# A graph network's opening stage: seven turned blocks leave PSUM in two copies, projection weights prepared earlier, bias added between the gates

## The chip, the cores and the metric

The kernel runs on one core of one Trainium2 chip. The metric is the device time of one launch in microseconds (us); lower is better.

## The reference

Four graph layers run one after the other on 6250 nodes of 256 features and 106250 edges sorted by target node. Each layer's output is added to its input and the sum is layer-normalised. Only the first layer, an attention layer, matters here:

```python
x_lin = (x @ W).reshape(N, H, C)                      # 6250 x 4 x 64
a_src = jnp.einsum('nhc,hc->nh', x_lin, att_src)
a_dst = jnp.einsum('nhc,hc->nh', x_lin, att_dst)
alpha = jax.nn.leaky_relu(a_src[src] + a_dst[dst], 0.2)
...
out = jax.ops.segment_sum(x_lin[src] * alpha_n[:, :, None], dst, num_segments=N)
return out.reshape(N, H * C) + bias
...
x = _layernorm(x + _L0_gnn_ref(x, edge_index, W, att_src, att_dst, bias))
```

## The kernel before

The kernel is a row of stages, each a block in which the five engines have their own instruction lists and wait for each other through semaphores; a stage starts when every engine has finished the one before. The opening stage, `lay_out_and_project`, is the only one that the change touches. It does two jobs at once, and the next stage, `aggregate_attention`, gathers by edge what both leave behind.

**Layout job.** The 106250 edges form 831 tiles of 128, and with the block boundaries 879 steps, padded to 885. GpSimd (POOL) gathers the edges of the steps into SBUF, steps on partitions (7 chunks of 128 steps, `CHUNKS`). VectorE (DVE) makes eight arrays of them (`arr`, `NARR` = 8: source rows, places, weights, starts, follows, ends, tile rows, relation rows) and counts each with `table_ok`. TensorE (PE) turns each array, seven 128x128 transposes (`table` on PE, L300), and ScalarE (ACT) copies them out of the PSUM tile `p_tr`, which has two banks (`table` on ACT, L364), counting `saved`. Then seven gates follow (`gate`, L307): DVE makes two diagonals of a chunk (`diagonals`), PE multiplies them with ones (L316), and DVE copies the result out (L501). After the seventh DVE spreads the gates over heads (L509 to L515).

**Projection job.** `Projection` multiplies 49 blocks of 128 nodes with the weights. For block n: PE turns x (`turn`, L632), ACT copies it to SBUF (`copy`, L653), PE multiplies (`multiply`, L641), ACT evacuates the product (`evacuate`, L666 and L669), and after every seven blocks SyncE (SP) stores them (`store`, L619). The stored rows use two buffers, so that block 21 can be evacuated only when the second store has landed (semaphore `put`, in `evacuate`). DVE prepares the weight matrix `wx` once (`prepare`, L673 to L690) and signals `ready`. DVE adds the bias to x in seven pieces of seven blocks (L516 to L522), each after its blocks were turned, since the projection needs x without the bias; then `split` (L698 to L702) cuts the scores into three bf16 parts.

**Order.** The helper `in_order` sets the order on PE and ACT alike: 16 projections; then eight times a table and a projection; then seven times a gate and two projections; then the remaining projections. Here `project(n)` turns block n and multiplies block n - 2.

Of the kernel before, what the change touches and what calls it, by code (L numbers as in the profile page):

```python
# [105 lines left out]
def lay_out_and_project(nc, sem, g, src, dst, etype, weight, x, W0, att_src, att_dst, bias):  # L106
# [3 lines left out]
    tab = nc.dram_tensor("edge_table", [TILES + 1, W], I32).ap()  # L110
    wtab = nc.dram_tensor("weight_table", [TILES + 1, P], FP32).ap()
    full = (TILES - 1) * P
    TURNS = 2
    NARR = 8
    PART = CHUNKS * P
    with Memory(nc) as sb:
# [37 lines left out]
        wraps = sb.sb("w_wraps", [P, 1], FP32)  # L154
        on_first = sb.sb("w_on_first", [P, 1], FP32)
        bias_sb = sb.sb("p0_bias", [P, DIM], FP32)
        p_tr = sb.ps("w_p_tr", [P, TURNS, 512])
        p_t = sb.ps("p0_pt", [P, 4, 512])
        p_first = p_t[:, 2:4, :].rearrange("p b c -> p (b c)")
        pr = Projection(nc, sem, sb, g, "p0", W0, att_src, att_dst, slots=4, y_slots=2,  # L160
# [34 lines left out]
        with nc.Block() as block:  # L195
# [41 lines left out]
            @block.sync  # L237
            def _(sp):
                sp.dma_start(first_i[:, :], dst.rearrange("(a n) -> a n", a=1)[:, 0:EDGES:P],
                             allow_slow_non_contiguous=True)\  # L240
                    .then_inc(first_in, 16)
                for to, a in ((0, src), (P, etype), (2 * P + 1, dst)):
                    sp.dma_start(tab[0:TILES - 1, to:to + P],
                                 a[0:full].rearrange("(t e) -> t e", e=P)).then_inc(tabbed, 16)
                    sp.dma_start(tab[TILES - 1:TILES, to:to + TAIL],
                                 a[full:EDGES].rearrange("(t e) -> t e", t=1)).then_inc(tabbed, 16)

                sp.dma_start(tab[1:TILES, 2 * P:2 * P + 1],
                             dst[P - 1:full].rearrange("(t e) -> t e", e=1)[0:full - P + 1:P, :],
                             allow_slow_non_contiguous=True)\  # L250
                    .then_inc(tabbed, 16)
                sp.dma_start(wtab[0:TILES - 1, :],
                             weight[0:full, 0].rearrange("(t e) -> t e", e=P)).then_inc(tabbed, 16)
                sp.dma_start(wtab[TILES - 1:TILES, 0:TAIL],
                             weight[full:EDGES, 0].rearrange("(t e) -> t e", t=1))\
                    .then_inc(tabbed, 16)
                sp.wait_ge(filled, 3)
                sp.dma_start(tab[TILES - 1:TILES, TAIL:P], fill_i[:, 0:P - TAIL]).then_inc(tabbed, 16)
                sp.dma_start(tab[TILES - 1:TILES, P + TAIL:2 * P], fill_i[:, 0:P - TAIL])\
                    .then_inc(tabbed, 16)  # L260
                sp.dma_start(tab[TILES - 1:TILES, 2 * P + 1 + TAIL:W],
                             fill_i[:, 2 * P:3 * P - TAIL]).then_inc(tabbed, 16)
                sp.dma_start(wtab[TILES - 1:TILES, TAIL:P], fill_f[:, 0:P - TAIL])\
                    .then_inc(tabbed, 16)
                sp.dma_start(tab[TILES:TILES + 1, 0:2 * P], fill_i[:, 0:2 * P]).then_inc(tabbed, 16)
                sp.dma_start(tab[TILES:TILES + 1, 2 * P:W], fill_i[:, 2 * P:3 * P + 1])\
                    .then_inc(tabbed, 16)
                sp.dma_start(tab[0:1, 2 * P:2 * P + 1], fill_i[:, 3 * P + 2:3 * P + 3])\
                    .then_inc(tabbed, 16)
                sp.dma_start(wtab[TILES:TILES + 1, :], fill_f[:, P:2 * P]).then_inc(tabbed, 16)  # L270
                sp.dma_start(bias_sb[:, :], bias.partition_broadcast(P)).then_inc(bias_in, 16)

                pr.store(sp, 0)
                sp.wait_ge(rows_read, 1)
                whole = (CHUNKS - 1) * P
                sp.dma_start(tile_i[:, 0:CHUNKS - 1, :],
                             tab[0:whole, 0:2 * P].rearrange("(c p) e -> p c e", p=P))\
                    .then_inc(tile_in, 16)
                sp.dma_start(tile_i[0:TILES - whole, CHUNKS - 1, :], tab[whole:TILES, 0:2 * P])\
                    .then_inc(tile_in, 16)  # L280
                sp.wait_ge(marked, 2)
                for h in range(HEADS):
                    sp.dma_start(g.marks[:, h, :].rearrange("(c p) e -> p c e", p=P), mrow[:, :, :])\
                        .then_inc(stored, 16)
                sp.dma_start(g.places.rearrange("(c p) e -> p c e", p=P), dlb[:, :, :])\
                    .then_inc(stored, 16)
                for c in range(1, GROUPS):
                    pr.store(sp, c)
                    if c == GROUPS - 2:
                        sp.wait_ge(saved, NARR * CHUNKS)  # L290
                        sp.dma_start(g.rel_rows[:, :], rel_kept[:, :]).then_inc(stored, 16)
                sp.wait_ge(stored, 16 * (HEADS + 2))
                pr.stored(sp)

            @block.tensor
            def _(pe):

                def table(a):

                    pe.wait_ge(table_ok, a + 1)  # L300
                    for c in range(CHUNKS):
                        n = a * CHUNKS + c
                        if n >= TURNS:
                            pe.wait_ge(saved, n - TURNS + 1)
                        nc.tensor.transpose(p_tr[:, n % TURNS, 0:P], arr[:, a, c, :], g.ident[:, :])\
                            .then_inc(turned, 1)

                def gate(c):

                    pe.wait_ge(gate_diag, 2 * c + 2)  # L310
                    if c == 0:
                        pe.wait_ge(saved, NARR * CHUNKS)
                    if c >= 2:
                        pe.wait_ge(gate_saved, c - 1)
                    for i in range(2):
                        last = nc.tensor.matmul(p_tr[:, c % 2, i * P:(i + 1) * P], ones[:, :],  # L316
                                                diags[:, c % 2, i, :], start=True, stop=True)
                    last.then_inc(gate_turned, 1)
# [43 lines left out]
            @block.scalar  # L362
            def _(act):
                def table(a):  # L364
                    for c in range(CHUNKS):
                        z = min((c + 1) * P, TILES if a >= 6 else STEPP)
                        n = a * CHUNKS + c
                        act.wait_ge(turned, n + 1)
                        act.activation(OUTS[a][:, c * P:z], p_tr[:, n % TURNS, 0:z - c * P],
                                       ACT.Copy).then_inc(saved, 1)  # L370

                def gate(c):
                    pass

                def project(n):
                    if n < BLOCKS:
                        pr.copy(act, n)
                    if n >= 2:
                        pr.evacuate(act, n - 2)

                act.wait_ge(first_in, 16)
                pr.load_weights(act)
                for c in range(GROUPS):
                    z = min((c + 1) * GROUP, BLOCKS - 1)
                    act.dma_start(g.X[:, c * GROUP:z, :],
                                  x[c * GROUP * P:z * P, :].rearrange("(b p) d -> p b d", p=P))\
                        .then_inc(x_in[c], 16)
                act.wait_ge(cleared, 1)
                act.dma_start(g.X[0:LAST, BLOCKS - 1, :], x[(BLOCKS - 1) * P:NODES, :])\
                    .then_inc(x_in[GROUPS - 1], 16)  # L390
                act.wait_ge(pr.ready, 1)
                in_order(table, gate, project)

            @block.vector
            def _(dve):
# [8 lines left out]
                for n, a in enumerate(range(0, TILES, 512)):  # L404
# [5 lines left out]
                                              ALU.max, ALU.add))  # L410
                dve.tensor_scalar(ind[:, :], sidx[:, :], cnt[:, 2:3], None, ALU.is_ge)\
                    .then_inc(starts, 1)
                dve.wait_ge(bdone, 1)
                w.step(dve, dve.tensor_copy(bcol[:, :], p_tr[:, 0, 0:2 * CHUNKS]))
                b = bcol[:, :].rearrange("p (c l) -> p c l", l=2)
# [17 lines left out]
                w.step(dve, dve.tensor_tensor(newt[:, :], b[:, :, 0], b[:, :, 1], ALU.is_equal))  # L433
                w.step(dve, dve.tensor_scalar(shift[:, :], b[:, :, 1], -float(P), None, ALU.mult))
                w.step(dve, dve.memset(mrow[:, :, P:P + 1], 0.0))
                pr.prepare(dve)

                dve.wait_ge(rows_in, 32 * CHUNKS)
                dve.tensor_copy(rowf[:, :, :], rowi[:, :, :]).then_inc(rows_read, 1)
# [52 lines left out]
                                          ALU.mult).then_inc(gate_diag, 1)  # L492

                dve.wait_ge(const, 10)
                diagonals(0)
                for c in range(CHUNKS):
                    z = min((c + 1) * P, STEPP)
                    if c + 1 < CHUNKS:
                        diagonals(c + 1)
                    dve.wait_ge(gate_turned, c + 1)  # L500
# [13 lines left out]
                dve.tensor_scalar(g.opens[:, :], along[:, 1, 0:STEPP:K], on_first[:, 0:1], None,  # L514
                                  ALU.mult).then_inc(opens_ok, 1)  # L515

                dve.wait_ge(bias_in, 16)
                for c in range(GROUPS):
                    dve.wait_ge(pr.turned, (c + 1) * GROUP)
                    dve.tensor_tensor(g.X[:, group_of(c), :], g.X[:, group_of(c), :],  # L520
                                      bias_sb[:, :].unsqueeze(1).to_broadcast([P, GROUP, DIM]),
                                      ALU.add).then_inc(biased, 1)  # L522
                pr.split(dve)


# [1418 lines left out]
```

## Time and profile before

| | |
|---|---|
| median of three runs | 6866.55 us (6865.47 to 6869.27) |
| the profiled execution | 6870.9 us, of which the span is 6869.1 us |
| opening stage, last instruction of DVE ends | 126.57 us from the span's start |
| busy in the span: PE, DVE, ACT, POOL | 4703.5, 4329.2, 3220.5, 4107.2 us |

Times in the rows below are microseconds from the start of the span unless marked ns. A bracket at the end of a row says how long the engine was idle before it and what it waited for; "issue" is a wait that the profile puts down to nothing. A row with x7 is seven like instructions in one. SPq, ACTq and DVEq are the instruction queues of these engines, where DMA issues and waits stand.

### The profile page before, as it was taken

The page shows a single profiled execution, that of the slowest core. Times are in us where ns is not written, and L with a number is a line of the kernel's source. Part 1 is how long each engine was busy: PE and PEld are TensorE (multiplying, and loading weights), DVE is VectorE, ACT ScalarE, POOL GpSimd, SP SyncE. Part 2 cuts the span into 40 slices and gives each one's busy share as a digit, 9 for nine tenths or more (in the row PEclk, how much of TensorE's full clock was granted, in tenths as well). Part 3 has the DMA queues.
Part 4 walks back from the last instruction along what each step waited for, and adds up shares of the span by engine and source line. Part 5 has one row for each costly group of instructions (what it writes and reads, how often), then busy time and mean ns, then how long its engine had stood idle before and what let it go on. Part 6 is the DMA issues. An engine that isn't in the chain of part 4 may idle for free. (4 is left out here: it accounts for less than half of the span.)

```text
span 6869.1 us, 97168 instructions
## 1 busy us (share of the span) xinstructions
PE 4703.5 (68%) x17079; PEld 3304.1 (48%) x17079; DVE 4329.2 (63%) x14950; ACT 3220.5 (47%) x12358; POOL 4107.2 (60%) x4331
## 2 busy tenths in 40 slices
PE   5777777345556565777777667777779998655554
PEld 4444444133333354444444444444458886333332
DVE  4788888755555554787778777787761101555555
ACT  3777777600000034788888577777753332000001
POOL 2777777167777711777777277777720002777775
PEclk8777777677787787777777777777789999777877
DMA  5555555333333311444444444454444444333333
GB/s 162 161 162 162 164 163 162 101 108 106 106 106 106 106 40 53 138 138 138 137 139 139 132 135 138 138 140 138 137 140 164 159 152 134 106 106 106 106 106 115
DMA packets 432045, 884.38 MB, mean 129 GB/s; under 512 B 81889, under 2 KB 262957, under 8 KB 431437
## 3 DMA queue, kind: packets, MB, share of 16 engines
q0 software_dynamic: 207024, 581.79, 30.7%
q1 hardware_dynamic: 217505, 289.36, 13.0%
q10 hardware_dynamic: 6924, 6.92, 0.3%
q8 instruction: 178, 2.92, 0.2%
q14 instruction: 414, 3.39, 0.2%
HBM read 710.50 MB, written 168.96 MB: 128 GB/s over the span
## 5 line engine op out<-in xcount | busy, mean ns | idle before, releaser
L810 POOL DMA_INDIRECT sb_a_rows<-gat_rows,sb_src_rows x2637 | 2516.7, 954 | 1281.4 <-issue 1272.9
L911 ACT ACTIVATE sb_a_rows<-sb_a_rows,sb_a_ex 128x65 f32<-128x65 f32 x10548 | 2546.9, 335 | 5.7
L881 PE MATMUL ps_a_psum<-sb_a_rows,sb_a_onehot 128*128 128x268 f32 x5274 | 2004.0, 527 | 411.2 <-DVE sb_a_onehot L923 247.0
L1188 PE MATMUL ps_a_psum<-sb_a_rows,sb_a_onehot 128*128 x3516 | 1215.8, 502 | 1001.4 <-ACTq L1173 509.9
L881 PEld LDWEIGHTS ps_a_psum<-sb_a_rows,sb_a_onehot 128*128 128x128 f32 x5274 | 1224.5, 254 | 944.9 <-DVE sb_a_onehot L923 671.3
L1188 PEld LDWEIGHTS ps_a_psum<-sb_a_rows,sb_a_onehot 128*128 128x128 f32 x3516 | 816.9, 247 | 1399.7 <-issue 1267.8
L1163 POOL DMA_INDIRECT sb_a_rows<-relation_rows,sb_tile_rows x831 | 787.0, 947 | 997.0 <-SPq L1148 744.1
L942 DVE TENSOR_TENSOR sb_sums<-sb_sums,ps_a_psum 128x268 f32 x2460 | 1054.2, 429 | 37.2 <-PE ps_a_psum L881 20.4
L1163 POOL DMA_INDIRECT sb_a_rows<-node_rows,sb_tile_rows x831 | 786.6, 947 | 407.4 <-issue 226.9
L923 DVE TENSOR_SCALAR sb_a_onehot<-sb_iota_f,sb_place 128x128 f32<-128x128 f32 x2637 | 804.9, 306 | 37.3 <-issue 34.1
L1478 PE MATMUL ps_rel_py<-sb_rel_w,sb_rel_xt 128*128 128x256 f32 x3136 | 687.2, 380 | 1.8 <-ACT sb_rel_out L1493 1.8
L854 PE MATMUL ps_a_pnode<-sb_scores,sb_a_turned 128*128 x2655 | 350.1, 193 | 434.3 <-issue 377.5
L1478 PEld LDWEIGHTS ps_rel_py<-sb_rel_w,sb_rel_xt 128*128 128x128 f32 x3136 | 593.6, 191 | 81.3 <-ACT sb_rel_out L1493 2.2
L1202 DVE TENSOR_SCALAR sb_a_onehot<-sb_iota_f,sb_place,sb_edge_w 128x128 f32<-128x128 f32 x879 | 324.1, 369 | 426.4 <-POOLq L1153 198.9
L854 PEld LDWEIGHTS ps_a_pnode<-sb_scores,sb_a_turned 128*128 128x128 bf16 x2655 | 266.4, 101 | 591.4 <-issue 524.2
L1216 DVE TENSOR_TENSOR sb_sums<-sb_sums,ps_a_psum 128x256 f32 x879 | 370.6, 422 | 236.9 <-PE ps_a_psum L1188 224.8
L1687 ACT ACTIVATE sb_mlp_zt<-ps_mlp_pt 128x256 f32<-128x256 f32 x49 | 17.9, 380 | 1065.9 <-PE ps_mlp_pt L1633 1065.9
L1216 DVE TENSOR_TENSOR sb_x<-sb_x,ps_a_psum 128x256 f32 x879 | 370.6, 422 | 227.4 <-PE ps_a_psum L1188 217.1
L556 ACT ACTIVATE sb_end_std<-sb_end_std 128x7 f32<-128x7 f32 x7 | 1.4, 197 | 1060.8 <-DVE sb_end_std L551 1060.8
L1493 ACT ACTIVATE sb_rel_out<-ps_rel_py 128x512 f32<-128x512 f32 x392 | 233.8, 597 | 434.6 <-PE ps_rel_py L1478 434.6
L906 ACT ACTIVATE sb_a_ex<-sb_a_alpha 128x124 f32<-128x124 f32 x177 | 54.3, 307 | 794.2 <-DVE sb_a_alpha L1052 794.2
L1198 DVE TENSOR_SCALAR sb_a_onehot<-sb_iota_f,sb_place 128x128 f32<-128x128 f32 x879 | 268.9, 306 | 235.9 <-issue 176.7
(208 smaller groups left out, 3424.5 us busy)
## 6 DMA issues: line engine op xcount, KB each, us to landing
relation_rows<-sb_rel_out SPq DMA_DIRECT2D x98, 1024.0 KB, 4.4
sb_a_turned<-edge_to_node SPq DMA_DIRECT2D x118, 480.0 KB
sb_a_rows<-gat_rows,sb_src_rows POOLq DMA_INDIRECT x2637
sb_a_places<-places_in_block SPq DMA_DIRECT2D x59, 480.0 KB
edge_to_node<-sb_a_turned SPq DMA_DIRECT2D x59, 480.0 KB
gat_rows<-sb_p_rows SPq DMA_DIRECT2D x21, 938.0 KB, 4.3
sb_f_own_rows<-gat_rows SPq DMA_DIRECT2D x20, 938.0 KB
sb_a_rows<-node_rows,sb_tile_rows POOLq DMA_INDIRECT x831
```

The costliest lines, as they stand in the source:

```text
L810: pool.indirect_dma_start(out=G[:, q % SLOTS, k, :], out_offset=None, in_=g.table, in_offset=bass.IndirectOffsetOnAxis(ap=g.rows[:, q * K ...
L854: last = nc.tensor.matmul(p_node[:, k * 6 * HEADS:(k + 1) * 6 * HEADS], turned01[:, k * P:(k + 1) * P], g.scores[:, bass.ds(blk[k], 1), :, ...
L881: nc.tensor.matmul(p_sum[:, k % OHS, 0:ROW], onehot[:, k % OHS, :], G[:, b, k, :], start=True, stop=True).then_inc(summed, 1)
L911: last = act.activation(part, part, ACT.Copy, scale=ex[:, b, k * HEADS + h:k * HEADS + h + 1])
L923: dve.tensor_scalar(onehot[:, k % OHS, :], g.iota_f[:, :], g.place[:, bass.ds(s, 1)], None, ALU.is_equal)\
L942: dve.tensor_tensor(acc, acc, p_sum[:, k % OHS, 0:ROW], ALU.add)\
L1163: pool.indirect_dma_start(out=G[:, t % HOLD, :], out_offset=None, in_=table, in_offset=bass.IndirectOffsetOnAxis(ap=rows[:, t:t + 1], axis ...
L1188: nc.tensor.matmul(p_sum[:, k % OHS, 0:DIM], onehot[:, k % OHS, :], flat(G[:, bass.ds(slot[k], 1), :]), start=True, stop=True).then_inc(su ...
L1198: dve.tensor_scalar(onehot[:, k % OHS, :], g.iota_f[:, :], g.place[:, bass.ds(s, 1)], None, ALU.is_equal)\
L1202: dve.tensor_scalar(onehot[:, k % OHS, :], g.iota_f[:, :], g.place[:, bass.ds(s, 1)], weights[:, bass.ds(s, 1)], ALU.is_equal, ALU.mult).t ...
L1216: dve.tensor_tensor(acc, acc, p_sum[:, k % OHS, 0:DIM], ALU.add)\
L1478: last = self.nc.tensor.matmul(self.p_y[:, n % self.BANKS, r * DIM:(r + 1) * DIM], self.xT[:, j % 2, f * P:(f + 1) * P], self.w3[:, f, n * ...
```

## The change

Three things change, all in the opening stage. A table's seven transposes now go to the two banks of `p_tr` as four and three side by side, and ACT takes each bank out with one copy, 512 wide and 373 wide (319 for the last two tables), where it made seven copies of at most 128. `pr.prepare` stands on DVE ahead of the wait for `bdone` and no longer after `mrow`'s memset. The seven additions of the bias no longer stand together after the gates: three stand ahead of the first diagonals, one in the middle of the gate loop, three after the gates.

```diff
-    TURNS = 2
+    PARTS = ((0, 4), (4, CHUNKS))
...
-                        sp.wait_ge(saved, NARR * CHUNKS)
+                        sp.wait_ge(saved, NARR * 2)
...
                     pe.wait_ge(table_ok, a + 1)
-                    for c in range(CHUNKS):
-                        n = a * CHUNKS + c
-                        if n >= TURNS:
-                            pe.wait_ge(saved, n - TURNS + 1)
-                        nc.tensor.transpose(p_tr[:, n % TURNS, 0:P], arr[:, a, c, :], g.ident[:, :])\
-                            .then_inc(turned, 1)
+                    for i, (c0, c1) in enumerate(PARTS):
+                        if a:
+                            pe.wait_ge(saved, (a - 1) * 2 + i + 1)
+                        for c in range(c0, c1):
+                            last = nc.tensor.transpose(p_tr[:, i, (c - c0) * P:(c - c0 + 1) * P],
+                                                       arr[:, a, c, :], g.ident[:, :])
+                        last.then_inc(turned, 1)
...
-                    for c in range(CHUNKS):
-                        z = min((c + 1) * P, TILES if a >= 6 else STEPP)
-                        n = a * CHUNKS + c
-                        act.wait_ge(turned, n + 1)
-                        act.activation(OUTS[a][:, c * P:z], p_tr[:, n % TURNS, 0:z - c * P],
+                    for i, (c0, c1) in enumerate(PARTS):
+                        z = min(c1 * P, TILES if a >= 6 else STEPP)
+                        act.wait_ge(turned, 2 * a + i + 1)
+                        act.activation(OUTS[a][:, c0 * P:z], p_tr[:, i, 0:z - c0 * P],
                                        ACT.Copy).then_inc(saved, 1)
...
+                pr.prepare(dve)
                 dve.wait_ge(bdone, 1)
...
                 w.step(dve, dve.memset(mrow[:, :, P:P + 1], 0.0))
-                pr.prepare(dve)
...
+                def add_bias(c):
+                    dve.wait_ge(pr.turned, (c + 1) * GROUP)
+                    dve.tensor_tensor(g.X[:, group_of(c), :], g.X[:, group_of(c), :],
+                                      bias_sb[:, :].unsqueeze(1).to_broadcast([P, GROUP, DIM]),
+                                      ALU.add).then_inc(biased, 1)
+
+                dve.wait_ge(bias_in, 16)
+                for c in range(3):
+                    add_bias(c)
                 diagonals(0)
                 for c in range(CHUNKS):
                     z = min((c + 1) * P, STEPP)
+                    if c == 4:
+                        add_bias(3)
                     if c + 1 < CHUNKS:
                         diagonals(c + 1)
...
+                for c in range(4, GROUPS):
+                    add_bias(c)
                 pr.split(dve)
```

On ACT, in the second table (`sb_place`) and the projection behind it, before the change:

```order
L369 ACTIVATE sb_place<-ps_w_p_tr 128x128 x6
L369 ACTIVATE sb_place<-ps_w_p_tr 128x117
L653 ACTIVATE sb_p_yt<-ps_p_pt 128x256
L666 ACTIVATE sb_p_rows<-ps_p_py 128x4x65
L669 ACTIVATE sb_p_v<-ps_p_py 128x4x2
```

The same place after it (the lines of `Projection` have moved down by seven in the file):

```order
L369 ACTIVATE sb_place<-ps_w_p_tr 128x512
L369 ACTIVATE sb_place<-ps_w_p_tr 128x373
L660 ACTIVATE sb_p_yt<-ps_p_pt 128x256
L673 ACTIVATE sb_p_rows<-ps_p_py 128x4x65
L676 ACTIVATE sb_p_v<-ps_p_py 128x4x2
```

Seven copies have become two; the three instructions of the projection stand where they stood.

On DVE, from the comparison that makes `ind` to the gather's arrays, after the change (`sb_w_bcol` is the first thing that waits for `bdone`, `sb_w_tid` the offsets of POOL's gathers):

```order
L411 TENSOR_SCALAR sb_w_ind<-sb_w_sidx,sb_w_cnt 128x897
L682 MEMSET sb_p_rows 128x56
L683 MEMSET sb_p_rows 128x56
L688 COPY sb_p_wx<-sb_p_w 128x4x64 x2
L692 TENSOR_TENSOR sb_p_yt<-sb_p_w,sb_p_att 128x256
...
L415 COPY sb_w_bcol<-ps_w_p_tr 128x14
L418 TENSOR_TENSOR sb_w_tid_f<-sb_w_sid,sb_w_bcol 128x7
```

The preparation (two memsets, two copies, four products and four reductions) stood behind all that `sb_w_bcol` leads to, and stands now ahead of it.

On DVE, from the last small operation of the tables into the gates, after the change:

```order
L487 TENSOR_SCALAR sb_w_on_first<-sb_w_pid 128x1
L497 TENSOR_TENSOR sb_x<-sb_x,sb_p_bias 128x1792 x3
L491 TENSOR_SCALAR sb_w_diags<-sb_ident,sb_w_small 128x128 x4
L512 COPY sb_sums<-ps_w_p_tr 128x2x128
L491 TENSOR_SCALAR sb_w_diags<-sb_ident,sb_w_small 128x128 x2
L512 COPY sb_sums<-ps_w_p_tr 128x2x128
```

Three bias additions now stand between the tables and the first four diagonals; before, the diagonals followed at once and all seven additions stood together behind the gates.

## Rows read from the trace of the kernel before

**Rows 1.** Timeline of DVE: start, duration, instructions, at the stage's end.

```profile
109.62 13.65 DVE L520 TENSOR_TENSOR sb_x<-sb_x,sb_p_bias 128x1792 f32<-128x1792 f32 x7
123.16 0.35 DVE L698 CAST sb_scores<-sb_p_v 128x336 bf16<-128x336 f32 x1
...
126.36 0.21 DVE L702 CAST sb_scores<-sb_p_rest 128x56 bf16<-128x56 f32 x1
```

**Rows 2.** Timeline of SyncE, last store and first load of the next stage.

```profile
117.28 0.36 SPq L619 DMA_DIRECT2D gat_rows<-sb_p_rows  x1
128.13 0.38 SPq L822 DMA_DIRECT2D sb_a_places<-places_in_block  x1
```

**Rows 3.** Waits of SyncE: line, releaser, us in total, times, longest.

```profile
SPq L625 <- DMA gat_rows<-sb_p_rows: 3.9, 1, 3.9
```

**Rows 4.** Timeline of all engines, where the projections begin.

```profile
22.50 0.17 DVE L414 COPY sb_w_bcol<-ps_w_p_tr 128x14 f32<-128x14 f32 x1 [9.38 <-PE ps_p_pt L348]
...
28.18 1.10 POOL L231 DMA_INDIRECT sb_w_rowi<-edge_table,sb_w_tid  x1 [24.15 <-DMA weight_table<-sb_w_fill_f]
...
30.66 1.07 DVE L431 TENSOR_TENSOR sb_block_of<-sb_sums,ps_p_py 1x885 int32<-1x885 f32 x1 [3.47 <-PE ps_p_py L357]
...
32.38 0.10 DVE L675 MEMSET sb_p_rows<- 128x56 f32 x1
...
33.30 1.28 ACT L653 ACT_TABLE_LOAD   x1 [33.30 <-issue]
...
36.76 0.94 ACT L653 ACTIVATE sb_p_yt<-ps_p_pt 128x256 f32<-128x256 f32 x3 [2.18 <-DVEq L690]
...
37.29 2.10 PE L641 MATMUL ps_p_py<-sb_p_wx,sb_p_yt 128*128 128x264 f32 x4 [5.20 <-ACT sb_p_yt L653]
...
39.18 0.63 PE L632 MATMUL ps_p_pt<-sb_ident,sb_x 128*128 128x128 f32 x2
...
41.37 0.63 PE L632 MATMUL ps_p_pt<-sb_ident,sb_x 128*128 128x128 f32 x2
```

**Rows 5.** Timeline of PE: the first of eight table steps, and the first gate.

```profile
55.49 0.38 PE L305 MATMUL ps_w_p_tr<-sb_ident,sb_sums 128*128 128x128 f32 x2
56.37 0.50 PE L305 MATMUL ps_w_p_tr<-sb_ident,sb_sums 128*128 128x128 f32 x2 [0.50 <-ACT sb_src_rows L369]
...
57.93 0.38 PE L632 MATMUL ps_p_pt<-sb_ident,sb_x 128*128 128x128 f32 x2
58.15 1.06 PE L641 MATMUL ps_p_py<-sb_p_wx,sb_p_yt 128*128 128x264 f32 x4
59.04 0.38 PE L305 MATMUL ps_w_p_tr<-sb_ident,sb_sums 128*128 128x128 f32 x2
...
83.93 0.61 PE L316 MATMUL ps_w_p_tr<-sb_w_diags,sb_w_ones 128*128 128x128 f32 x4
```

**Rows 6.** A later stage's line of ACT: duration ns least, median, most.

```profile
L1493 ACT ACTIVATE sb_rel_out<-ps_rel_py x392: 589/597/619, 5094.0 to 5775.3; 128x512 f32<-128x512 f32 x196
```

**Rows 7.** Groups of ACT, 55 to 84 us: busy us, mean ns, idle before.

```profile
L653 ACT ACTIVATE sb_p_yt<-ps_p_pt 128x256 f32<-128x256 f32 x9 | 3.5, 385 | 0.0
L666 ACT ACTIVATE sb_p_rows<-ps_p_py 128x260 f32<-128x260 f32 x8 | 3.1, 388 | 4.0 <-PE ps_p_py L641 4.0
```

**Rows 8.** Timeline of DVE: the first table array, and the first diagonals.

```profile
48.92 1.08 DVE L446 COPY sb_sums<-sb_sums 128x896 f32<-128x896 f32 x1
...
63.30 0.88 DVE L491 TENSOR_SCALAR sb_w_diags<-sb_ident,sb_w_small 128x128 f32<-128x128 f32 x4
```

**Rows 9.** SyncE's second store: its issue (timeline), and us to landing (DMA view).

```profile
61.34 3.02 SPq L619 DMA_DIRECT2D gat_rows<-sb_p_rows  x1
...
gat_rows<-sb_p_rows SPq DMA_DIRECT2D x1, 938.0 KB, 9.7
```

**Rows 10.** Stretches: length; busy PE, PEld, DVE, ACT, POOL; granted clock; DMA share; GB/s.

```profile
55.00:84.00 29.00, 21.79 (x108) 14.84 (x108) 8.93 (x27) 18.65 (x82) 0.00 (x0) 1.00 0.64 133
...
102.00:118.00 16.00, 14.75 (x78) 12.00 (x76) 15.35 (x17) 9.85 (x42) 0.00 (x0) 1.00 0.42 147
```

More of the change, by code:

```diff
@@ L156, in lay_out_and_project @@
         bias_sb = sb.sb("p0_bias", [P, DIM], FP32)
-        p_tr = sb.ps("w_p_tr", [P, TURNS, 512])
+        p_tr = sb.ps("w_p_tr", [P, 2, 512])
         p_t = sb.ps("p0_pt", [P, 4, 512])
@@ L311, in gate @@
                     if c == 0:
-                        pe.wait_ge(saved, NARR * CHUNKS)
+                        pe.wait_ge(saved, NARR * 2)
                     if c >= 2:
@@ L515, in _ @@
                                   ALU.mult).then_inc(opens_ok, 1)
[L517 to L522, printed above, removed]
+                for c in range(4, GROUPS):
+                    add_bias(c)
                 pr.split(dve)
```

## The prediction

> **What bounds the kernel now.** A stage ends when its slowest engine ends, so I read first who ends the opening stage, then walk back along each engine. The timeline of DVE shows the end: seven bias additions from 109.62, then `split`, whose last instruction ends at 126.36 + 0.21 = 126.57 us [rows 1]. The timeline of SyncE has the last store issued at 117.28 and the next stage's first load at 128.13, that is 1.56 after DVE's end [rows 2], and its waits show that the last store landed 3.9 us after its issue of 0.36, at 121.54 [rows 3]. So DVE ends the stage, 5.03 us after SyncE would let it. From the start of the additions DVE has 16.95 us of work that waits for nobody: 13.54 for the additions (109.62 to 123.16, 1.93 each) and 3.41 for `split`.
>
> Before that DVE follows PE. The first gate's matmuls start at 83.93 [rows 5], though DVE had begun the diagonals at 63.30 [rows 8]: DVE waits some 20 us for PE. PE in turn needs 83.93 - 55.49 = 28.44 us for eight steps of a table and a projection, 3.55 each, and in a table it waits for ACT after every pair of transposes [rows 5]. And PE came to the tables at 55.49, later than the first array was ready (48.92 + 1.08 = 50.00 [rows 8]), because the projections started late: their first multiplication at 37.29, behind ACT's first copy at 36.76, which waited for `prepare` on DVE (2.18 us, behind a table load that ended at 33.30 + 1.28 = 34.58) [rows 4].
>
> **The change, part by part.**
>
> *Preparation earlier.* Before, DVE runs it from 32.38 to about 36.7, 4.3 us [rows 4]. Now it stands in the 9.38 us that DVE idled before `sb_w_bcol` at 22.50 [rows 4], from 13.12 on. It needs the weights, and no row shows when they landed. From below they are there at 13.1 and it ends at 17.4; from above they come so late that it ends after 22.50 and moves all behind it. That chain has slack: the offsets for POOL are three small operations behind `sb_w_bcol`, about 0.8 us, so ready at 23.3, and the first gather starts at 28.18 behind another DMA; the row that PE's multiplications wait for, L431, ends at 31.73; ACT is free at 34.58 [rows 4]. So 2.8 us of lateness cost nothing. I take nothing. Without that cover each further microsecond costs one, up to the 2.18 that is gained. ACT's first copy is then at 34.58, and all projections move by 2.18: PE reaches the first table at 53.31. DVE's arrays don't move, since they wait for the gathers, which don't move. The first is ready at 50.00, the last before 63.30 [rows 8], while PE asks for the eighth at about 66.5 (below), so no table waits for DVE.
>
> *Tables in two copies.* Two transposes in a row and the start of the next multiplication are 58.15 - 57.93 = 0.22 us apart, so 0.11 per transpose; a projection takes 59.04 - 57.93 = 1.11 [rows 5]. Seven transposes without a wait make 0.77, a step 1.88. Can ACT follow? A copy of 128x512 out of PSUM takes 0.597 us [rows 6]. The one of 373 columns lies between the 0.385 of 256 columns [rows 7] and that, 0.49 by interpolation. With the projection's two large instructions (0.385 and 0.388 [rows 7]) and the small third one of at most 0.2 this is 2.06 if nothing overlapped. Consecutive ACT instructions do overlap by about 0.1 each (three copies of 0.385 stand in 0.94 [rows 4, 7]), so some 1.6. PE's 1.88 is the larger: a step is between 1.88 (PE alone) and 2.06 (ACT without overlap), and I take 1.88. PE only waits for a bank that the table before had filled, a whole projection earlier. The eight steps are 15.04, and PE is at the first gate at 68.35.
>
> *Three additions ahead of the diagonals.* DVE is free at 63.30 [rows 8]. Three additions of 1.93 [rows 1] take it to 69.1, the first two diagonals (four in 0.88 [rows 8]) to 69.55. Their own wait, for block 20 to be turned, is over by about 62. So the gate waits 1.2 us for DVE, and starts at 69.6: everything from the gates on is 83.93 - 69.6 = 14.3 us earlier. This wait also covers the table steps: they could take 2.03 each for nothing. The fourth addition, in the loop, holds DVE 1.93 us where the diagonals of the next gate have two gate steps to go; free.
>
> *A store that comes due.* The second store was issued at 61.34, took 3.02 to issue since the queue was full, and landed 9.7 us on, at 71.04 [rows 9]. It waits for arrays of DVE, not for projections, so it won't be earlier. Evacuation of block 21 needs it. Before, that came at about 84, now it is due at 68.5. ACT waits there until 71.0 and ends the evacuation at 71.5; PE's next multiplication that needs the bank would be due at 71.35, so PE loses 0.25. The lower bound is nothing, and every microsecond that the store is later costs one. The shift is 14.05.
> The Trainium skill, page "DMA: Bandwidth & Descriptors", section "Anatomy of one DMA", prices a DMA at about 2.0 us plus its bytes at 436 GB/s, for GpSimd's path: an estimate of 4.2 us for 938 KB, landing at 65.5, and the sum below would be 19.2 in place of 19.0; the row of a full queue decides here.
>
> *The end.* DVE begins the last three additions at 109.62 - 14.05 = 95.57. Two take it to 99.4. The third needs block 48 turned, which stands three multiplications of 0.89 [rows 5] and one evacuation of 0.6 ahead of the last store's issue (117.28 - 3.3 = 114.0), so now 99.95: addition to 101.9, `split` to 105.3. SyncE issues the last store at 117.28 - 14.05 = 103.23 and sees it land 4.26 later [rows 2, 3], at 107.5. **SyncE is now last.** The stage ends at 107.5 and not at 126.57: 19.0 us less. All later stages start that much earlier, and nothing in them depends on when they start.
>
> Against the profiled execution: 6870.9 - 19.0 = 6851.9. That execution is 4.35 us above the median of the runs; from the median, 6866.55 - 19.0 = **6847.5 us**.
>
> **Rivals.**
> *Table steps stay coupled.* If PE still meets ACT twice in a table with the wait that it has today (0.50 in the rows [rows 5]), a step costs about 2.9, eight 23.2, the gate comes at 76.5 and the shift is 7.4. The last store then lands at 114.1, and the gain is 12.4: 6854.1. For it: ACT idled 4.0 us ahead of eight evacuations [rows 7], so the two engines do wait for each other. Against it: each bank is waited for a whole table later.
> *The last store doesn't bind*, because it lands sooner: DVE's 105.3 ends the stage, gain 21.3, 6845.3.
> *Slower: PE's clock.* The pair of turns took 0.63 us at 39.18, and a projection 41.37 - 39.18 = 2.19 in place of 1.11 [rows 4, 5], though the granted clock of the rows is 1.00 (the higher level, 2.4 GHz) there as in all the stage [rows 10]. If the denser PE work of the new stage ran at that pace, the 34 projections behind the first table would cost 1.08 more each and 56 transposes 0.11 each, 43 us, less 19: 6890. It decides from about 18 slow projections on. Against it: the clock stayed at 1.00 through 102 to 118 with PE busy 14.75 of 16.00 us [rows 10], which is as dense as the new tables.
> *Given back or lost in the rest.* A few microseconds of the other 6740 differ between two builds; between 6 and 19 lost would end at 6853 to 6866.
>
> **How the numbers follow.** Chances: forecast 0.65 (own range 6844.5 to 6850.5, the spread of the runs and the quarter terms); coupled tables 0.12; store not binding 0.08; given back 0.10; slow clock or another loss 0.05. A measurement of this kernel can tell about 0.2% from no change, 13.7 us, so the bound is 6852.8. The forecast and the non-binding store lie beyond it, with a few hundredths of the others: faster 0.78, within 0.2% 0.17, slower 0.05. The range leaves the slow clock and the far end of "given back" out: 6842 to 6857.
>
> **What would show it.** Right: ACT's first copy follows the table load at 34.6 at once; eight table steps of 1.9 us; two ACT copies per table of about 0.6 and 0.5; a first gate at 69 to 70 that waits about 1 us for DVE's diagonals; an evacuation on ACT that waits for the second store until 71; only three additions behind the gates; and the last wait of the stage on SyncE for its store, with the next stage's first load at about 109. Wrong: `sb_w_bcol` much after 25; transposes that wait for ACT; matmuls at twice their time after 45 us; or a second store that lands after 73.

## The result, and the profile after the change

The changed kernel takes 6851.8 us, median of 11 runs (6848.63 to 6855.89), against 6869.27 us of the kernel before on the same chip (11 runs, 6865.47 to 6874.77). The ratio is 0.9975, 95% interval 0.9966 to 0.9984, so 17.4 us faster with an interval of about 11 to 23. The forecast was 19.0 us less, which from the median of three runs made 6847.5 us. The median came out 4.3 us above that; 2.7 of it is the kernel before, whose median was 6866.55 in the three runs and is 6869.27 in these eleven. The profiled execution took 6851.2 us, its span 6849.4, which is 19.7 less than that of before.

The end of the stage on DVE, in the timeline of the changed kernel (start, duration, instructions):

```profile
93.56 3.95 DVE L497 TENSOR_TENSOR sb_x<-sb_x,sb_p_bias 128x1792 f32<-128x1792 f32 x2
98.06 2.02 DVE L497 TENSOR_TENSOR sb_x<-sb_x,sb_p_bias 128x1792 f32<-128x1792 f32 x1 [0.54 <-PE ps_p_pt L639]
100.00 0.33 DVE L705 CAST sb_scores<-sb_p_v 128x336 bf16<-128x336 f32 x1
...
103.17 0.21 DVE L709 CAST sb_scores<-sb_p_rest 128x56 bf16<-128x56 f32 x1
```

Against [rows 1], three additions are left behind the gates in place of seven, the last of them waits 0.54 us until its blocks are turned, and DVE ends at 103.38, not 126.57. SyncE, in the timeline and the waits:

```profile
101.21 0.36 SPq L626 DMA_DIRECT2D gat_rows<-sb_p_rows  x1
107.00 0.38 SPq L829 DMA_DIRECT2D sb_a_places<-places_in_block  x1
...
SPq L632 <- DMA gat_rows<-sb_p_rows: 3.9, 1, 3.9
SPq L195 <- PEq L195: 0.2, 1, 0.2
```

The store's issue ends at 101.21 + 0.36 = 101.57, and it lands at 101.57 + 3.9 = 105.5, 2.1 us behind DVE's end; after it SyncE waits for the other engines only 0.2 us. SyncE ends the stage, and the next one's first load is issued at 107.00, 21.1 us before that of [rows 2].

The beginning, in the timeline of all engines:

```profile
17.42 0.49 DVE L688 COPY sb_p_wx<-sb_p_w 128x256 f32<-128x256 f32 x2 [4.84 <-DMA sb_p_att<-L_gnn_att_dst]
...
21.03 0.42 DVE L694 TENSOR_REDUCE sb_p_wx<-sb_p_yt 128x4 f32<-128x256 f32 x1
...
21.77 0.17 DVE L415 COPY sb_w_bcol<-ps_w_p_tr 128x14 f32<-128x14 f32 x1 [0.31 <-PE ps_p_pt L349]
...
26.51 1.10 POOL L231 DMA_INDIRECT sb_w_rowi<-edge_table,sb_w_tid  x1 [22.48 <-DMA weight_table<-sb_w_fill_f]
...
29.81 1.82 ACTq L389 DMA_DIRECT2D sb_x<-x  x1
...
31.72 1.28 ACT L660 ACT_TABLE_LOAD   x1 [31.72 <-PE ps_p_pt L639]
...
33.01 0.94 ACT L660 ACTIVATE sb_p_yt<-ps_p_pt 128x256 f32<-128x256 f32 x3
...
33.54 2.10 PE L648 MATMUL ps_p_py<-sb_p_wx,sb_p_yt 128*128 128x264 f32 x4 [2.19 <-ACT sb_p_yt L660]
...
37.38 0.38 PE L639 MATMUL ps_p_pt<-sb_ident,sb_x 128*128 128x128 f32 x2
```

The preparation waits 4.84 us for the weights and is over 0.31 us before `sb_w_bcol` could start: the 9.38 of [rows 4] were just enough. ACT's first copy now follows the table load at once. The table load in turn stands right behind ACT's issue of its last load of x, which ends at 29.81 + 1.82 = 31.63. In the kernel before it was the same, 1.58 us later: the issue ended at 31.69 + 1.52 = 33.21 and the table load started at 33.30. From the timeline of that kernel:

```profile
31.69 1.52 ACTq L389 DMA_DIRECT2D sb_x<-x  x1
```

The tables, in the timeline of PE, with the first gate behind them:

```profile
50.71 0.93 PE L305 MATMUL ps_w_p_tr<-sb_ident,sb_sums 128*128 128x128 f32 x7
51.47 0.38 PE L639 MATMUL ps_p_pt<-sb_ident,sb_x 128*128 128x128 f32 x2
51.69 1.06 PE L648 MATMUL ps_p_py<-sb_p_wx,sb_p_yt 128*128 128x264 f32 x4
52.58 0.93 PE L305 MATMUL ps_w_p_tr<-sb_ident,sb_sums 128*128 128x128 f32 x7
...
67.76 0.71 PE L317 MATMUL ps_w_p_tr<-sb_w_diags,sb_w_ones 128*128 128x128 f32 x4 [1.89 <-DVE sb_w_diags L491]
```

Seven transposes stand in one row without a wait, and a step takes 52.58 - 50.71 = 1.87 us where [rows 5] had 3.55. The first gate starts at 67.76 and waited 1.89 us for DVE's diagonals. On ACT, in its timeline, a table is now two copies in 0.97 us, and the second store of [rows 9] has somebody waiting for it:

```profile
53.22 0.97 ACT L369 ACTIVATE sb_place<-ps_w_p_tr 128x512 f32<-128x512 f32 x2
...
68.85 0.39 ACT L673 ACTIVATE sb_p_rows<-ps_p_py 128x260 f32<-128x260 f32 x1 [3.18 <-DMA gat_rows<-sb_p_rows]
```

### The profile page after: what moved, and what is told of

The parts are those of the page before. It is cut to its first block and busy times, and to the rows that moved or that the text cites. A ratio compares the mean times of both kernels' runs of the same rounds, so it can differ in the third digit from the quotient of the medians.

```text
span 6849.4 us, 97129 instructions
## 1 busy us (share of the span) xinstructions
PE 4686.6 (68%) x17079; PEld 3294.3 (48%) x17079; DVE 4327.6 (63%) x14950; ACT 3214.8 (47%) x12318; POOL 4107.6 (60%) x4331
## 5 line engine op out<-in xcount | busy, mean ns | idle before, releaser
L1195 PE MATMUL ps_a_psum<-sb_a_rows,sb_a_onehot 128*128 x3516 | 1202.0, 497 | 1014.7 <-ACTq L1180 543.7
```

The lines of the kernel that those rows point to most:

```text
L1195: nc.tensor.matmul(p_sum[:, k % OHS, 0:DIM], onehot[:, k % OHS, :], flat(G[:, bass.ds(slot[k], 1), :]), start=True, stop=True).then_inc(su ...
```

## Experiments

Five places in the trace tell the runs apart: the start of the first table array on DVE (A), the first table on PE (T), the first gate on PE (g), the first gather of the next stage on POOL (G), and what is left of the span behind G. All from the profiled executions, in us; the time is the median of all runs, the ratio that to the kernel before in the same session.

| kernel | A | T | g | G | G - A | G - g | rest | time | ratio, 95% |
|---|---|---|---|---|---|---|---|---|---|
| before | 48.92 | 55.49 | 83.93 | 128.82 | 79.90 | 44.89 | 6740.3 | 6869.27 | |
| changed | 47.05 | 50.71 | 67.76 | 107.69 | 60.64 | 39.93 | 6741.7 | 6851.8 | 0.9975 (0.9966 to 0.9984) |
| tables only | 49.48 | 55.23 | 70.23 | 116.47 | 66.99 | 46.24 | 6738.5 | 6857.54 | 0.9982 (0.9973 to 0.9991) |
| bias only | 54.16 | 55.30 | 84.60 | 124.43 | 70.27 | 39.83 | 6737.3 | 6862.63 | 0.9989 (0.9980 to 0.9998) |
| preparation only | 48.90 | 54.07 | 82.51 | 127.40 | 78.50 | 44.89 | 6741.0 | 6868.35 | 0.9997 (0.9988 to 1.0006) |
| without preparation | 49.67 | 54.66 | 70.38 | 111.40 | 61.73 | 41.02 | 6741.9 | 6852.45 | 0.9974 (0.9963 to 0.9984) |
| two ahead | 48.74 | 52.12 | 67.51 | 109.39 | 60.65 | 41.88 | 6740.2 | 6852.8 | 0.9977 (0.9968 to 0.9986) |
| and store first | 47.55 | 53.15 | 68.14 | 108.00 | 60.45 | 39.86 | 6744.3 | 6850.1 | 0.9971 (0.9960 to 0.9982) |
| store split | 47.85 | 52.19 | 68.56 | 106.95 | 59.10 | 38.39 | 6740.9 | 6849.67 | 0.9972 (0.9962 to 0.9982) |
| all moves | 48.58 | 53.34 | 68.34 | 106.67 | 58.09 | 38.33 | 6745.8 | 6848.24 | 0.9968 (0.9957 to 0.9980) |
| weights late | 49.55 | 55.32 | 70.32 | 110.19 | 60.64 | 39.87 | 6739.0 | 6852.96 | 0.9977 (0.9968 to 0.9986) |
| changed, again | 47.28 | 50.91 | 67.99 | 109.61 | 62.33 | 41.62 | 6737.5 | 6852.01 | 0.9975 (0.9965 to 0.9985) |
| all moves, again | 47.27 | 51.96 | 66.96 | 105.11 | 57.84 | 38.15 | 6740.4 | 6846.99 | 0.9966 (0.9952 to 0.9979) |

**Tables only.** The kernel before with the new `table` on PE and ACT and nothing else.

```diff
-    TURNS = 2
+    PARTS = ((0, 4), (4, CHUNKS))
...
-                    for c in range(CHUNKS):
+                    for i, (c0, c1) in enumerate(PARTS):
```

> Only the tables leave PSUM in two copies; preparation and bias additions stay where they were. Theory (the stage ends with its slowest engine, and each part is worth what it moves on that engine): eight table steps of 1.88 us from about 55.5, the first gate at 70.5 in place of 83.9, all seven additions still behind the gates, DVE still last; the next stage's first gather at 115.4 in place of 128.8, 13.4 us faster in all. Rival (the bias move made most of the gain, PE and ACT stay coupled in the tables): steps of 2.9 us, first gather at about 123.5, 5 us faster.

T to g is 15.0 us where it was 28.4, and the gate comes 13.7 us earlier. G comes 12.35 earlier, since G - g is 1.35 longer; 1.1 of that is a wait of PE behind the first gate, in the timeline of PE:

```profile
71.79 0.38 PE L632 MATMUL ps_p_pt<-sb_ident,sb_x 128*128 128x128 f32 x2
73.27 0.91 PE L641 MATMUL ps_p_py<-sb_p_wx,sb_p_yt 128*128 128x264 f32 x3 [1.11 <-ACT sb_p_v L669]
```

PE waits there for ACT's evacuation of block 21, and that for the second store. The time is 12.4 us down. The coupled rival is out.

**Bias only.** The kernel before with the additions in their new places.

```diff
+                for c in range(3):
+                    add_bias(c)
                 diagonals(0)
...
+                    if c == 4:
+                        add_bias(3)
...
-                for c in range(GROUPS):
...
+                for c in range(4, GROUPS):
+                    add_bias(c)
```

> Only the bias additions move; tables and preparation as before. Theory: DVE's tail loses four additions, 7.7 us, but SyncE then waits for the last store, which lands at 121.5; the additions ahead of the diagonals lie in DVE's 20 us wait and move no gate. First gather at about 123.8, 5.0 us faster. Rival (parts add up): 7.7 us faster, first gather at 121.1.

G is 4.4 us earlier. DVE ends at 120.1, and SyncE's waits (line, releaser, total) name the store:

```profile
SPq L632 <- DMA gat_rows<-sb_p_rows: 3.9, 1, 3.9
SPq L195 <- PEq L195: 0.2, 1, 0.2
```

So 7.7 us of work left the tail and the stage gained only what SyncE allowed: G - g is 5.06 us less, the 5.0 expected. The time, 7.3 us down within 1.4 to 13.7, can't tell 5.0 from 7.7; the trace can.

The other 0.6 is at g, which came 0.67 us later than in the kernel before. This execution's first array was late (A at 54.16), and in the timeline of PE:

```profile
55.30 0.44 PE L305 MATMUL ps_w_p_tr<-sb_ident,sb_sums 128*128 128x128 f32 x2 [0.96 <-DVE sb_sums L446]
...
57.78 1.94 PE L648 MATMUL ps_p_py<-sb_p_wx,sb_p_yt 128*128 128x264 f32 x4
```

PE waited 0.96 us for the array and a little for ACT after each pair of transposes. The granted clock then fell to 0.50 (58 to 60 us), and this projection took 1.94 us in place of 1.06; from 62 on it was 1.00 again. T to g is 29.3 us for 28.4.

**Preparation only.**

```diff
+                pr.prepare(dve)
                 dve.wait_ge(bdone, 1)
...
-                pr.prepare(dve)
```

> Only the preparation of the weights moves. Theory: the projections start 2.2 us earlier (behind ACT's table load, not behind the preparation), up to 4.8 if the slow first matmuls also end sooner; the coupled table steps of 3.55 us never wait for DVE's arrays, so everything behind moves by the same amount: 2 to 4.5 us faster, first gather at 124.5 to 126.8. Rival (weights land too late, the chain behind the wait is pushed): no gain or a loss of about 1 us.

The weights came later in this execution, in the timeline of DVE:

```profile
19.48 0.49 DVE L681 COPY sb_p_wx<-sb_p_w 128x256 f32<-128x256 f32 x2 [6.42 <-DMA sb_p_att<-L_gnn_att_dst]
...
23.65 0.17 DVE L415 COPY sb_w_bcol<-ps_w_p_tr 128x14 f32<-128x14 f32 x1
```

`sb_w_bcol` stands at 23.65 with no wait for PE, about 1.2 us later than in the kernel before, yet the first array starts at 48.90 and the first multiplication at 35.75: the lateness disappears in the slack of POOL and ACT. All from T on is 1.42 us earlier, less than the 2 to 4.5 expected, and the time does not show it.

**Without preparation.** The changed kernel with `pr.prepare` behind `mrow`'s memset again.

```diff
-                pr.prepare(dve)
                 dve.wait_ge(bdone, 1)
...
+                pr.prepare(dve)
```

> The changed kernel with the preparation back in its old place. Theory: in the changed kernel the first gate waits 1.9 us for DVE's diagonals, so of the 2 to 4.8 us by which the earlier preparation brings the tables forward most is idle time there. Without it the tables start at about 54 to 55.5, end at 69 to 70.5, the gate's wait for DVE shrinks to under 1 us, and the first gather is at 108.5 to 110, that is 1 to 2.5 us later than in the changed kernel. Rival (parts add up): 2.2 to 4.8 us later, in full.

G is 3.7 us later than in the changed kernel, but 2.6 of that is the first array (49.67 for 47.05), and nothing that the first array waits for in the program waits for the preparation; from A to G it is 1.1 us. The gate's wait for DVE is down to 0.55. The time is that of the changed kernel within the measurement, 6852.45. Beside the other two parts, the preparation is worth about 1 us, counted from A and from one execution of this version, and the time does not show it.

**Two ahead.** The changed kernel with two additions ahead of the diagonals, the third inside the gate loop.

```diff
-                for c in range(3):
+                for c in range(2):
                     add_bias(c)
...
-                    if c == 4:
-                        add_bias(3)
+                    if c in (2, 4):
+                        add_bias(2 if c == 2 else 3)
```

> The changed kernel with two additions ahead of the diagonals in place of three, the third in the gate loop (ahead of the diagonals of the fourth gate). Theory: the first gate no longer waits 1.9 us for DVE and comes 2.0 us sooner after the first table array, but ACT's evacuation of block 21 still waits for the second store, which follows DVE's arrays; PE then loses 1.5 to 2 us behind the first gate, and the stage ends within 0.5 us of where it ends in the changed kernel, counted from the first table array. Rival (the store's wait is harmless, since PE lost nothing to it in the changed kernel): the whole 2 us arrive at the next stage's first gather.

In the timeline of PE:

```profile
67.51 0.71 PE L317 MATMUL ps_w_p_tr<-sb_w_diags,sb_w_ones 128*128 128x128 f32 x4 [0.23 <-DVE sb_w_diags L491]
...
71.26 1.13 PE L648 MATMUL ps_p_py<-sb_p_wx,sb_p_yt 128*128 128x264 f32 x4 [1.71 <-ACT sb_p_v L676]
```

The wait of 1.89 is 0.23, and 1.71 have appeared behind the gate. G - A is 60.65, as before the edit to 0.01 us. The gain went into the store's wait.

**And store first.** The same, with SyncE's second store ahead of the marks.

```diff
+                pr.store(sp, 1)
                 sp.wait_ge(marked, 2)
...
-                for c in range(1, GROUPS):
+                for c in range(2, GROUPS):
```

> As the one with two additions ahead, and SyncE issues the second store ahead of the marks and places in place of behind them. Theory: the store lands before 62, ACT does not wait for it, PE loses nothing behind the first gate, and the 2 us arrive: from the first gate to the last store 33.4 us, and the first gather 2 us sooner than in the changed kernel, counted from the first table array. Rival (other DMA traffic is the limit, and the order only moves the wait): the marks or a later store hold somebody, and nothing is gained.

The store was issued at 53.83 and landed after 4.3 us in place of some 10; neither ACT nor PE waits for it, and g to G is 39.86 again. The issue and the DMA view (size, us to landing):

```profile
53.83 0.36 SPq L627 DMA_DIRECT2D gat_rows<-sb_p_rows  x1
...
gat_rows<-sb_p_rows SPq DMA_DIRECT2D x1, 938.0 KB, 4.3
```

But G - A fell only by 0.2, not by 2: the tables started at 53.15, 2.4 us later than in the changed kernel, since in this execution the projections started 1.2 us later and three of them were slow at the start, not two; and T + 15.0 is the gate. With both waits gone, PE's own line from the first projection decides. So the store's part of the theory is shown, and the 2 us counted from A are not.

**Store split.** The changed kernel with its last store as five blocks and two.

```diff
+CUT = 5
...
+                for a, z in ((0, CUT), (CUT, GROUP)):
+                    sp.wait_ge(pr.evac, c0 + z)
+                    sp.dma_start(g.table[(c0 + a) * P:(c0 + z) * P, :]
+                                 .rearrange("(b p) r -> p b r", p=P), pr.rows[:, i, a:z, :])\
+                        .then_inc(stored, 16)
```

> The changed kernel with its last store in two pieces, five blocks as soon as they are there and two at the end. Theory (the wait of SyncE for the last store ends the stage): the last piece lands 2.3 to 2.8 us after its issue in place of 4.3, the stage ends 1.5 to 2 us sooner after the last evacuation, and DVE, 2.1 us behind SyncE's end before, becomes about as late. Rival (something else ends the stage): from the last evacuation to the next stage's first gather it stays at 6.5 us.

The DMA view (size, us to landing) and SyncE's waits:

```profile
gat_rows<-sb_p_rows SPq DMA_DIRECT2D x1, 670.0 KB, 3.5
gat_rows<-sb_p_rows SPq DMA_DIRECT2D x1, 268.0 KB, 2.8
...
SPq L196 <- DMA gat_rows<-sb_p_rows: 2.3, 1, 2.3
```

The wait of 3.9 is 2.3, and g to G is 38.39 for 39.93, so 1.5 us. That the last store's landing ends the stage is shown.

**All moves.** "And store first" and "store split" together, with a third addition in the loop, and the first part of `split` ahead of the last addition.

```diff
+                    if c in (2, 4, 6):
+                        add_bias(1 + c // 2)
...
+                for c in range(5, GROUPS):
+                    add_bias(c)
+                    if c == 5:
+                        pr.split(dve, ((0, (GROUPS - 1) * GROUP),))
+                pr.split(dve, (((GROUPS - 1) * GROUP, BLOCKS),))
```

> The changed kernel with all of it: two additions ahead of the diagonals and three in the gate loop, the second store ahead of the marks, the last store in two pieces, the first part of the score splitting ahead of the last addition. Theory: 2.0 us at the first gate and 1.5 to 2 at the end, first gather 3.5 to 4 us sooner than in the changed kernel counted from the first table array, and about 21 us under the kernel before in time. Rival (DMA luck ahead of the tables, some 2 us either way, is all that is left): the difference to the changed kernel does not show in the trace.

G - A is 58.09, 2.6 us less than in the changed kernel, not the 3.5 to 4 expected: again PE's line from the projections sets the gate. The time is 20.4 us under that of before.

**Weights late.** The changed kernel with `pr.load_weights` behind the first two loads of x.

```diff
-                pr.load_weights(act)
                 for c in range(GROUPS):
+                    if c == 2:
+                        pr.load_weights(act)
```

> The changed kernel with the loads of the projection weights issued behind the first two loads of x. Theory (the preparation is hidden only as long as the weights land before about 18 us; past that each microsecond is paid): the weights land at 24 to 26, the preparation ends at 28.5 to 30.5, the row that waits for it moves by 7 to 8 us, the first gather by 2 to 4 and the first multiplication to 38 or 39; the stage ends 3 to 4.5 us later than in the changed kernel. Rival (the chain has slack enough): the first table array comes no later than in the other runs, 47 to 49 us, and the stage ends as in the changed kernel.

The preparation starts at 22.98, `sb_w_bcol` stands at 27.14 (5.4 us later than in the changed kernel), the first gather of the layout job at 29.05 and the first multiplication at 37.81, 4.3 us later than in the changed kernel; G is 2.5 us later than there, and only 0.6 later than in its second execution. The time, 6852.96, is the changed kernel's. My cost of 3 to 4.5 us was too high. The weights came earlier than I thought, and counted from the first array nothing is lost: G - A is 60.64 us in both. The tables started 4.6 us later, but the gate, which had waited 1.89 us for DVE, no longer waits. Whether the edit or the execution made A itself 2.5 us later, this one trace does not show.

**Changed, again,** and **all moves, again.** No edit to the kernels above; both on one chip.

> The changed kernel once more, on the same chip as the next one. Theory: the first table array starts anywhere between 47 and 49 us, by how soon the tables of edges land, while from there to the next stage's first gather it is 60.6 us again within 0.5; the time is 0.9970 to 0.9978 of before. Rival (the shift of the stage was luck of one execution): from the first array to the gather it is over 62.

> The version with all further moves once more, beside the changed kernel. Theory: 58.1 us from the first array to the first gather, 2.5 us less than the changed kernel, and a time 2 to 4 us under it. Rival (the variation of the rest of the kernel, 6737 to 6746 us behind the first gather so far, covers it): no difference in time.

G - A of the changed kernel is 62.33 in this execution, outside what I expected and over the 62 of the rival. The stretches of PE (length; busy PE, PEld, DVE, ACT, POOL; granted clock; DMA share; GB/s) and its timeline show where the 1.7 us are:

```profile
66.00:68.00 2.00, 0.08 (x2) 0.01 (x1) 2.00 (x4) 0.00 (x0) 0.00 (x0) 1.00 1.10 324
68.00:70.00 2.00, 2.00 (x9) 1.79 (x10) 1.15 (x5) 0.73 (x3) 0.00 (x0) 0.67 0.94 277
70.00:72.00 2.00, 2.00 (x7) 1.48 (x7) 0.00 (x0) 0.81 (x3) 0.00 (x0) 0.50 0.07 21
72.00:74.00 2.00, 2.00 (x14) 1.76 (x13) 0.81 (x3) 0.85 (x3) 0.00 (x0) 0.98 0.00 0
```

```profile
67.99 0.71 PE L317 MATMUL ps_w_p_tr<-sb_w_diags,sb_w_ones 128*128 128x128 f32 x4 [1.92 <-DVE sb_w_diags L491]
...
68.84 1.97 PE L648 MATMUL ps_p_py<-sb_p_wx,sb_p_yt 128*128 128x264 f32 x4
```

PE had stood still for 1.92 us ahead of the gate. Then the granted clock fell to 0.50, the lower level of 1.2 GHz, and two projections ran slow (1.97 for 1.06 us) until it rose again by 74. In the first execution, after a wait of 1.89, it stayed at 1.00. The second gate stands 4.45 us behind the first, where it was 2.77 in the first execution (70.53 - 67.76): the slow stretch is all of the 1.7 us. What lowered the clock is not shown. Both times that it fell in these traces PE had just waited, 1.92 us here and 0.96 us and some smaller waits in "bias only"; but waits of 1.89 (the changed kernel), 1.71 ("two ahead") and 1.21 ("store split") left it at 1.00. In the six executions in which the gate's wait is gone or under 0.3 us ("tables only", "two ahead", "and store first", "all moves" twice, "weights late") it stayed at 1.00 from 46 to 101 us.

The version with all moves had 57.84 us from A to G, and its runs on this chip (five, 6843.9 to 6848.12) all lie below all of the changed kernel's (nine, 6848.9 to 6854.2): medians 6846.99 and 6852.01, 5.0 us apart, more than the 2 to 4 expected. The version is the best here, about 23 us under the kernel before.

## Why the prediction held, and where its steps missed

**Who ends the stage: right.** DVE before, SyncE's store after, 2.1 us behind DVE; I had 2.2. "Bias only" shows the cap with one part, "store split" moves it.

**Tables: right in place and size.** 1.87 us a step for 1.88; two ACT copies fit beside a projection (0.97 for both). The rival of coupled steps fell.

**Sum of the parts.** Counted from the first table array, the stage is 79.90 - 60.64 = 19.3 us shorter, forecast 19.0; in the changed kernel's second execution, with the slow clock, it is 17.6. In time it was 17.4, and the median of 6851.8 lies above the 6844.5 to 6850.5 that I gave the forecast for itself, inside the 6842 to 6857 of all. The terms were less exact than the sum, and the two that missed most, the early projections and the second store, did no harm because DVE's diagonals set the gate:

- "DVE's arrays don't move" was the step that missed. They started 1.87 us sooner in the profiled execution [rows 8], because the layout job's first gather started at 26.51 and not 28.18. I take this for chance, since in the program neither the gather nor the array waits for the preparation, and the same code varies by as much: with the preparation in its new place A was 47.05 to 48.90 in eight executions ("weights late", whose loads differ, left out). It is not shown, though: with the old place it was 48.92, 49.48, 49.67 and 54.16, later than all eight, so a part of the 1.87 may belong to the change. With them DVE's diagonals and the gate came 1.9 us sooner than I wrote (67.76 for 69.6). Part of the 21.1 us between the two traces is that.
- "All projections move by 2.18" was too small here: the first multiplication came 3.75 us sooner, 1.58 of them because ACT's table load was itself sooner, behind loads of x that were issued sooner. Two projections were slow at the start, 3.84 us (33.54 to 37.38), where three had been, 5.98, and a third at full pace takes 1.11, so that 1.03 more were gained. T came 4.78 us sooner. Neither belongs to the edit: in "and store first" three were slow again. It bought little, since DVE then sets the gate, and the wait of 1.2 us that I had written was 1.89. "Without preparation" puts the part at 1.1 us counted from the array.
- "PE loses 0.25" at the second store: nothing in the changed kernel, since DVE's wait covered it, but 0.85, 1.11 and 1.71 in three versions in which PE was earlier or the store later. The mechanism was right and the term grows with each microsecond once the cover is gone. (The figures that I gave for it, 71.5 and 71.35, make 0.15 and not 0.25.) The estimate by the Trainium skill, page "DMA: Bandwidth & Descriptors", section "Anatomy of one DMA", of 4.2 us is for GpSimd's path and this store is SyncE's; it fits the store when it is issued ahead of the marks (4.3) and not behind them (9.9 in the changed kernel), and there the measurement decides.
- "All later stages start that much earlier" held for their start and not quite for the end. What is left of the span behind G varied from 6737.3 to 6745.8 in 13 executions, with no order that follows the edits. In the two traces compared first it took back 1.4 of the 21.1 us. What makes it vary I have not found out.

**The slow clock** was a rival for the whole stage, and in that size it is out: in the changed kernel's first execution the granted clock was 1.00 from 50.71 to 101.21. In two of the thirteen executions it fell to 0.50 for a few microseconds (two projections in "changed, again", one projection and a table's transposes in "bias only"). The forecast had no term for that.

**Preparation hidden: right, by 0.31 us** on the row that I named, with the slack behind it as the real cover: "preparation only" and "weights late" had `sb_w_bcol` 1.2 and 5.4 us later than the kernels that they started from and lost little.

## What to carry to other kernels

Where a stage ends with its slowest engine, work out the end of every engine after the change, not only of the one that is relieved: here four additions, 7.7 us of work, left DVE's tail and SyncE's store capped the gain. A wait that an edit removes lets the engine run into the next one, so look for buffers that are freed by a DMA behind a long queue before spending effort on the wait in front. And where the gain is a few microseconds, count from an event inside the stage, since the start of the stage and the rest of the kernel vary by as much as the terms that are compared.

## What the runs showed of the hardware

After a wait of PE of 1.9 us in a busy stretch the granted clock stayed at 1.00 in one execution and fell to 0.50 in another, with 4 us until it was back; after a wait of 0.96 us and some smaller ones it fell to 0.50 in a third ("bias only"). So the length of the wait alone does not tell which. A store of 938 KB landed 4.3 us after its issue when it was ahead of the marks, and 9.5 to 11.2 us after it, in ten executions, when SyncE had issued four stores of 451.5 KB and one of 224.0 KB just ahead of it. And two copies of 512 and 373 columns out of PSUM take ACT 0.97 us together. With the seven of at most 128, a table took PE 2.44 us (55.49 to 57.93 [rows 5]), waits for ACT included; with the two it takes 0.76 (50.71 to 51.47).
